# The other tile's attention probabilities computed with rows by key, and row sums by products with ones

**Profiler page.** One profiled execution on the slowest core, in us unless ns is written; L12 is line 12 of the kernel. 1 busy time (PEld: TensorE's weight loads), 2 busy tenths in 40 slices (PEclk: granted clock), 3 DMA queues, 4 the chain that ended last, 5 costly groups with the idle time before them and its releaser, 6 DMA issues.

```text
span 124.4 us, 2223 instructions; the slowest of 8 cores (123.3 to 124.4 us)
## 1 busy us (share of the span) xinstructions
PE 117.3 (94%) x724; PEld 92.0 (74%) x724; DVE 83.2 (67%) x222; ACT 67.7 (54%) x162; POOL 55.1 (44%) x68
## 2 busy tenths in 40 slices
PE   6989999899999999999999999988999997999991
PEld 2354557488989898899999976654678785789991
DVE  0458599876678974544485489899646799675331
ACT  4045899968979631331426549899426533333310
POOL 7360969999979999994040010000302003600000
PEclk9999999999999999999999999999999999999999
DMA  3999899999972000000000000000000000000001
GB/s 70 195 319 295 291 346 322 288 320 358 323 207 81 3 8 0 0 0 0 0 5 0 0 0 3 5 0 0 0 0 5 0 3 0 0 0 0 5 0 42
DMA packets 3755, 10.87 MB, mean 87 GB/s; under 512 B 544, under 2 KB 1184, under 8 KB 3744
## 3 DMA queue, kind: packets, MB, share of 16 engines
q1 hardware_dynamic: 3456, 10.51, 27.1%
q10 hardware_dynamic: 288, 0.23, 1.0%
HBM read 10.60 MB, written 0.13 MB: 86 GB/s over the span
## 4 chain that ended last, share of the span: by engine, by line
PE 74%; DVE 12%; ACT 4%; issue 4%; DMA 3%; DVEq 0%
PE gu L749 39%; PE dn L749 21%; PE tr L865 6%; ACT probs L467 4%; DMA x_gate<-x_own 3%; PE job L749 3%; PE tr L749 2%; DVE neg_max L695 2%; DVE h L651 1%; DVE pt L704 1%; DVE cw L622 1%; PE job L800 1%; DVE gu L637 1%; DVE stats L523 1%; DVE small_sb L598 1%
## 5 line engine op out<-in xcount | busy, mean ns | idle before, releaser
L355 POOL TENSOR_TENSOR w_lo<-raw,w_hi 128x512 fp32r<-128x512 f32 x30 | 39.6, 1355 | 5.9 <-ACT w_hi L375 5.9
L749 PE MATMUL gu<-w_hi,xt_hi 128*128 128x512 f32 x64 | 26.8, 419 | 0.7 <-DVE h L651 0.5
L749 PE MATMUL gu<-w_lo,xt_hi 128*128 128x512 f32 x64 | 25.1, 392 | 0.0
L657 DVE TENSOR_TENSOR ht_lo<-tr,ht_hi 128x512 fp32r<-128x512 f32 x18 | 12.4, 690 | 13.0 <-ACT ht_hi L375 13.0
L749 PE MATMUL gu<-w_hi,xt_lo 128*128 128x512 f32 x64 | 19.8, 391 | 0.0
L375 ACT ACTIVATE ht_hi<-tr 128x512 fp32r<-128x512 f32 x18 | 10.8, 599 | 15.4 <-PE dn L749 12.1
L375 ACT ACTIVATE w_hi<-raw 128x1024 fp32r<-128x1024 f32 x18 | 18.8, 1059 | 0.3
L749 PE MATMUL dn<-w_hi,ht_hi 128*128 128x256 f32 x72 | 18.4, 289 | 0.0
L749 PE MATMUL dn<-w_lo,ht_hi 128*128 128x256 f32 x72 | 18.0, 282 | 0.0
L637 DVE TENSOR_TENSOR gu<-gu,cw 128x256 f32<-128x256 f32 x26 | 10.9, 429 | 7.4 <-ACT h L434 7.1
L749 PEld LDWEIGHTS gu<-w_hi,xt_hi 128*128 128x128 f32 x64 | 12.0, 188 | 4.1 <-DVE h L651 1.3
(11 more groups left out here) (200 smaller groups left out, 179.4 us busy)
## 6 DMA issues: line engine op xcount, KB each, us to landing
raw<-weights SPq DMA_DIRECT2D x18, 512.0 KB, 16.2
wqvk<-qvk_w SPq DMA_DIRECT2D x1, 400.0 KB, 18.0
wo_sb<-wo SPq DMA_DIRECT2D x1, 256.0 KB, 16.4
x_gate<-x_other ACTq DMA_DIRECT2D x1, 160.0 KB, 4.0
x_gate<-x_own SPq DMA_DIRECT2D x1, 128.0 KB, 3.9
bo_sb<-bo SPq DMA_DIRECT2D x1, 128.0 KB, 16.6
out_x<-x_gate SPq DMA_DIRECT2D x1, 128.0 KB, 1.7
sim_bd<-sim ACTq DMA_DIRECT2D x1, 64.0 KB, 6.5
```

What stands on the lines that cost most here:

```text
L355: ins = V.tensor_tensor(w_lo[:, c, cols], raw[:, c, cols], w_hi[:, c, cols].bitcast(f32), ALU.subtract)
L657: V.tensor_tensor(ht_lo[:, n % 2, :], tr_banks[n % 2][:], ht_hi[:, n % 2, :].bitcast(f32), ALU.subtract).then_inc(ht_ready, 1)
L749: return nc.tensor.matmul(out_, lhs, rhs, start=start, stop=stop, **kw)
```

**Timings so far.**

- time, median of 3 runs: 126.64 us (126.38 to 127.3)
- profiled execution: 126.53 us, span of its slowest core 124.4 us
- spans of the 8 cores: 123.3 to 124.4 us
- granted TensorE clock: 1.000 on all cores
- busy: PE, DVE, ACT, POOL: 117.3, 83.2, 67.7, 55.1 us
- chain that ended last: PE 74%, DVE 12%, ACT 4%, issue 4%, DMA 3%
- ScalarE copy of 128x512 (line 375): 599 ns
- attention stage, 72.00 to 91.50 us: PE busy 17.94, DVE 15.84, ACT 15.17 us
- 91.50 to 106.00 us: PE busy 13.52 of 14.50 us

**Reference program.**

```python
x = x + 0.5 * moe(layernorm(x))
x = x + attention(layernorm(x))
x = x + 0.5 * moe(layernorm(x))

def attention(x):                     # k, v: one head of 16; q: 16 heads of 16
    q = (x @ Wq).reshape(Bsz, Tlen, H, D)
    k, v = x @ Wk, x @ Wv
    scores = einsum('bihd,bjd->bhij', q, k) / sqrt(D)
    attn = softmax(where(j <= i, scores, -inf))
    return einsum('bhij,bjd->bihd', attn, v).reshape(Bsz, Tlen, C) @ Wo + bo

def moe(x):                           # 32 experts of 96, top 8 of a softmax, 4 rerouted by similarity
...
    for wgu, wd, cw in experts:
        g, u = split(x @ wgu.T, 2)
        y = y + (silu(g) * u) @ wd.T * cw[:, None]
```

**Patch.** The other tile's blocks are computed a second time with keys in the rows (ST): the products of k and q, and less the query's maximum, which is transposed to one row of four heads (MT), copied, and added by a product with rows of ones. One exponential over the block then writes what the product with v reads, with no transposes of P for that tile. Row sums no longer come from ScalarE's accumulator or VectorE's reduction: PV has a second set of products with ones. The own tile's result and sums are scaled by the transposed factor (FT), added to the other tile's, and the reciprocal is taken of the joined sums, 128x128. The mixture's transposes have one bank instead of two, small jobs have three own banks instead of two. Unit 12's gate is a silu instead of a tanh, unit 12 is weighed on VectorE, and ScalarE's second router steps come ahead of unit 12's gates. All orders are new.

```diff
@@ step orders: attention and second router @@
...
-    SC 0 0, SC 0 2, SC 0 1, SC 0 3,
-    FL 6, XT 3, PT 0 0, FL 7, PT 0 1, KT 1, KV 0, PT 0 2, PV 0 0, PV 0 1, SC 1 0, SC 1 1, FL 8, PT 0 3, SC 1 2, FL 9, PT 1 0,
-    SC 1 3, PV 0 2, PV 0 3, PT 1 1, FL 10, PV 1 0, PT 1 2, FL 11, RT 0, PT 1 3, PV 1 1, PV 1 2, RT 1, PV 1 3, OW 0, XO 0, XO
-    1, OW 1, GU 12 0, RL 1, GU 12 1, GU 13 0, GU 13 1, R2a 1, GU 14 0, R2b 1 0, GU 14 1, GU 15 0, GU 15 1, GU 16 0, TR 12, GU
...
+    SC 0 1, SC 0 0, SC 0 2, XT 3,
+    SC 0 3, KV 0, KT 1, PT 0 0, FL 6, PT 0 1, PV 0 0, SC 1 0, SC 1 1, PT 0 2, PV 0 1, MT 1 0, SC 1 2, PT 0 3, MT 1 1, ST 1 0,
+    MT 1 2, ST 1 1, FT 0, SC 1 3, PV 1 0, ST 1 2, PV 1 1, MT 1 3, PV 0 2, PV 0 3, ST 1 3, FT 1, PV 1 2, FL 7, PV 1 3, XO 0, FL
+    8, OW 0, FL 9, XO 1, OW 1, GU 12 0, RL 1, GU 12 1, GU 13 0, R2a 1, R2b 1 0, GU 13 1, GU 14 0, GU 14 1, GU 15 0, GU 15 1,
+    TR 12, GU 16 0, GU 16 1,
...
 ACT_STEPS
...
-    SC 0 0, SC 0
-    1, XF 3, SC 0 2, KT 1, PT 0 1, SC 0 3, SC 1 0, CM 0, SC 1 1, SC 1 2, CM 1, SC 1 3, PT 1 1, RT 0, PT 1 3, RT 1, XH 4, XF 4,
-    GU 12 0, RL 1, GU 12 1, GU 13 0, GU 13 1, R2a 1, GU 14 0,
...
...
+    XF 3, SC 0
+    0, SC 0 1, KT 1, SC 0 2, SC 0 3, PT 0 2, MT 1 0, CM 0, MT 1 1, ST 1 0, MT 1 2, ST 1 1, FT 0, CM 1, MT 1 3, ST 1 2, ST 1 3,
+    FT 1, XH 4, XF 4, RL 1, R2a 1, GU 12 0, GU 12 1, GU 13 0, GU 13 1, GU 14 0,
...
 DVE_STEPS
...
-    LNa 3, SC 0 0, LNb 3, SC 0 1, SC 0 2, RS 0 0, PT 0 0, RS 0 1, SC 0 3, KV
-    0, KT 1, PT 0 2, SC 1 0, SC 1 1, PO 0, SC 1 2, PT 0 3, SC 1 3, PT 1 0, PO 1, SM 0, PT 1 2, SM 1, PN 0, PA 0, PN 1, PA 1,
-    OWA 0, XL 4, LNa 4, RL 1, R1a 1, MU 12 0, MU 12 1, R1b 1, R1e 1, R1d 1, R1f 1, MU 13 0, MU 13 1, R2b 1 0, MU 14 0, R2x 1
-    0, R2c 1, MU 14 1, R2d 1, R2e 1, R2f 1, R2g 1, UC 15 0,
...
...
+    LNa 3, LNb 3, SC 0 0, SC 0 1, SC 0 2, KV 0, SC 0 3, PT 0 0, KT 1, PT 0
+    1, SC 1 0, SC 1 1, SC 1 2, PT 0 3, SC 1 3, OF 0, PN 0, PA 0, OF 1, PN 1, PA 1, OWA 0, XL 4, LNa 4, RL 1, R1a 1, R1b 1, R1d
+    1, R1e 1, R1f 1, MU 12 0, R2b 1 0, MU 12 1, R2x 1 0, MU 13 0, R2c 1, MU 13 1, R2d 1, MU 14 0, R2e 1, R2f 1, MU 14 1, R2g
+    1, CW 12, UC 15 0,
...
 POOL_STEPS
...
-    LNp 2, LNp 3, CS 0, CS 1, PM 0, PM 1, LNp 4, CW 12, CW 14, CW 13
...
+    LNp 2, LNp 3, CS 0, FW 0, CS 1, FW 1, LNp 4, CW 13, CW 14
@@ banks and lists @@
-OWN_BANKS, LENT = 2, ("gu0", "gu1", "gu2", "tr0", "tr1")
+OWN_BANKS, LENT = 3, ("gu0", "gu1", "gu2", "tr")
-TANH_UNITS = [0, 12]
+TANH_UNITS = [0]
-WEIGHED = {"D": [], "P": [0, 1, 12, 14, 13]}
+WEIGHED = {"D": [12], "P": [0, 1, 13, 14]}
-FILLS = [13, 2, 3, 2, 7, 1, 2, 1, 2, 4, 1, 1]
+FILLS = [13, 2, 3, 2, 7, 1, 2, 1, 1, 4]
-        tr_banks, dn_bank = [bank(f"tr{i}") for i in range(2)], bank("dn")
+        tr_bank, dn_bank = bank("tr"), bank("dn")
@@ gpsimd @@
-                elif name == "PM":
-                    drained(pool, ("RT", n))
-                    drained(pool, ("PV", OWN, 2 * n + 1))
-                    V.tensor_tensor(own_t[:, n, :], own_t[:, n, :], recip_t[:, n, OWN, :], ALU.mult).then_inc(own_scaled, 1)
+                    V.tensor_tensor(shift[:, heads], neg_max[:, OTHER, heads].bitcast(f32), neg_max[:, OWN, heads].bitcast(f32), ALU.subtract).then_inc(shift_ready, 1)
+                elif name == "FW":
+                    heads = slice(2 * HB * n, 2 * HB * (n + 1))
+                    pool.wait_ge(factor_ready, n + 1)
+                    wide = factor[:, heads].rearrange("p (b a) -> p a b", b=2)[:, :, :, None].to_broadcast([P, HB, 2, D])
+                    V.tensor_copy(factor_wide[:, heads, :].rearrange("p (a b) d -> p a b d", b=2), wide).then_inc(wide_ready, 1)
@@ scalar @@
+                elif name == "MT":
+                    filled(act, step)
+                    copy(max_rows[:, rows_of(*step[1:]), :], job_bank(step)[0:HB, 0:P]).then_inc(drained_sem(step), 1)
+                elif name == "ST":
+                    t, c = step[1:]
+                    filled(act, step)
+                    p_free(act, t, c)
+                    nc.scalar.activation(pt[:, c, :], job_bank(step)[:], ACT.Exp).then_inc(drained_sem(step), 1)
-                elif name == "RT":
+                elif name == "FT":
                     filled(act, step)
-                    copy(recip_t[:, n].rearrange("p t n -> p (t n)"), job_bank(step)[:, 0:2 * P]).then_inc(drained_sem(step), 1)
+                    copy(factor_t[:, n, :], job_bank(step)[:, 0:P]).then_inc(drained_sem(step), 1)
@@ vector @@
-                elif name == "PO":
+                    V.tensor_copy(pt[:, c, :], job_bank(step)[:]).then_inc(drained_sem(step), 1)
+                elif name == "MT":
+                    filled(dve, step)
+                    V.tensor_copy(max_rows[:, rows_of(*step[1:]), :], job_bank(step)[0:HB, 0:P]).then_inc(drained_sem(step), 1)
+                elif name == "OF":
                     last = ("PV", OWN, 2 * n + 1)
                     filled(dve, last)
-                    V.tensor_copy(own_t[:, n, :], job_bank(last)[:, 0:P]).then_inc(drained_sem(last), 1)
-                elif name == "RS":
-                    t, c = step[1:]
-                    drained(dve, ("SC", t, c))
-                    V.tensor_reduce(row_sum[:, t, HB * c:HB * (c + 1)], probs[:, c % 2], AX, ALU.add).then_inc(row_summed, 1)
-                elif name == "SM":
-                    heads = slice(2 * HB * n, 2 * HB * (n + 1))
-                    dve.wait_ge(factor_ready, n + 1)
-                    if SUMMED:
-                        dve.wait_ge(row_summed, sum(s[0] == "RS" for s in DVE_STEPS[:DVE_STEPS.index(step)]))
-                    drained(dve, ("SC", OTHER, 2 * n))
-                    drained(dve, ("SC", OTHER, 2 * n + 1))
-                    def by_pair(ap):
-                        return ap.rearrange("p (b a) -> p a b", b=2)[:, :, :, None].to_broadcast([P, HB, 2, D])
-                    wide = [recip[:, t, heads, :].rearrange("p (a b) d -> p a b d", b=2) for t in (OWN, OTHER)]
-                    link(V.tensor_tensor(total[:, heads], row_sum[:, OWN, heads], factor[:, heads], ALU.mult))
-                    link(V.tensor_tensor(total[:, heads], total[:, heads], row_sum[:, OTHER, heads], ALU.add))
-                    link(V.reciprocal(total[:, heads], total[:, heads]))
-                    link(V.tensor_copy(wide[OTHER], by_pair(total[:, heads])))
-                    V.tensor_tensor(wide[OWN], wide[OTHER], by_pair(factor[:, heads]), ALU.mult).then_inc(recip_ready, 1)
+                    drained(dve, ("FT", n))
+                    V.tensor_tensor(joined[:, n], job_bank(last)[:, 0:2 * P].rearrange("p (s q) -> p s q", s=2),
+                                    factor_t[:, n, None, :].to_broadcast([P, 2, P]), ALU.mult).then_inc(drained_sem(last), 1)
                 elif name == "PN":
                     last = ("PV", OTHER, 2 * n + 1)
                     filled(dve, last)
-                    drained(dve, ("RT", n))
-                    V.tensor_tensor(attn_t[:, n * P:(n + 1) * P], job_bank(last)[:, 0:P], recip_t[:, n, OTHER, :], ALU.mult).then_inc(drained_sem(last), 1)
+                    drained(dve, ("PV", OWN, 2 * n + 1))
+                    V.tensor_tensor(joined[:, n], job_bank(last)[:, 0:2 * P].rearrange("p (s q) -> p s q", s=2), joined[:, n], ALU.add)\
+                        .then_inc(drained_sem(last), 1)
                 elif name == "PA":
                     drained(dve, ("PV", OTHER, 2 * n + 1))
-                    dve.wait_ge(own_scaled, n + 1)
-                    mine = attn_t[:, n * P:(n + 1) * P]
-                    V.tensor_tensor(mine, mine, own_t[:, n, :], ALU.add).then_inc(attn_ready, 1)
+                    link(V.reciprocal(joined[:, n, 1, :], joined[:, n, 1, :]))
+                    V.tensor_tensor(attn_t[:, n * P:(n + 1) * P], joined[:, n, 0, :], joined[:, n, 1, :], ALU.mult).then_inc(attn_ready, 1)
@@ tensor @@
-                    if n >= 2:
-                        pe.wait_ge(ht_ready, n - 1)
+                    if n >= 1:
+                        pe.wait_ge(ht_ready, n)
...
+                elif name == "MT":
+                    t, c = step[1:]
+                    pe.wait_ge(max_ready, rows_of(t, c) + 1)
+                    nc.tensor.transpose(job_bank(step)[0:HB, 0:P], neg_max[:, t, HB * c:HB * (c + 1)].bitcast(f32), ident[:]).then_inc(job_filled, 1)
+                elif name == "ST":
+                    t, c = step[1:]
+                    drained(pe, ("QT", c // 2))
+                    drained(pe, ("KT", t))
+                    dst = claim(step)
+                    by_head = dst[:].rearrange("p (w b n) -> p w b n", w=2, b=2)
+                    if t == OWN:
+                        pe.wait_ge(hide_ready, 1)
+                        mm(dst[:].rearrange("p (a n) -> p a n", a=HB), ident_b[:], hide[:, None, :].to_broadcast([P, HB, P]),
+                           True, False, skip_group_check=True)
+                    for b in range(2):
```

(97 more changed lines are left out.)

45 lines of the change are left out of this document (15 added, 30 removed).

**Outcome.** Change in run time: +3.6%.

| | before | after |
|---|---|---|
| time, median | 126.60 us | 131.48 us |
| ratio, 95% interval | | 1.036 (1.030 to 1.043) |
| span of the profiled execution's slowest core | 124.4 us | 130.0 us |
| granted TensorE clock of the 8 cores | 1.000 on all | 0.985 to 0.987 on six, 1.000 on two |
| busy PE, DVE, ACT, POOL | 117.3, 83.2, 67.7, 55.1 us | 122.4, 81.0, 63.3, 55.0 us |

In some executions, of the kernel before too, one or a few cores had a clock of 0.81 to 0.96 and the launch took 10 to 20 us longer; the medians count such executions (131.20 us after without the one that was of this kind), the ratios and intervals do not.

What follows compares the result with a forecast made beforehand. The prediction took VectorE's maxima and the chain behind them to bound the attention, and full gate banks the second router. Sum: 126.6 - 1.2 (attention) + 1.0 (router) = 126.4 us, range 124.9 to 128.2.

Steps and rivals of the forecast that it cites:

- strongest way to a slower kernel: Second router and attention: table load lands behind the one-hot copy, attention gains nothing, 128.3 us; slower by over 1% 0.26.
- The router's order: Second router: TensorE waits 1.5 to 2 us ahead of its fourth product, earlier cw returns 0.9; net loss 1.0 us.
- the wait of 0.90 us for weighed hidden values: Second router: TensorE's present 0.9 us wait, since cw comes at 104.6 us; the earlier cw gives it back.
- The attention: Attention stage: last maximum near 84.4 us as now, end about 89 us instead of 90.25, so 1.2 us earlier.
- The path behind it: Attention's end: transposed maxima 0.6, scores 0.8, exponential 0.7, products 0.7, sum 0.4, reciprocal 0.5 to 0.9, product 0.3 us.
- The reciprocal: Attention's end: last reciprocal, now 128 wide, estimated at 0.5 to 0.9 us; 8 columns took 0.20 us.
- The single transpose bank: Mixture's transposes: one bank costs nothing much, since a product lies between most transposes.

**Why the prediction was wrong.**

Forecast was no change, 126.4 us within 124.9 to 128.2; measured was 131.48 us against 126.60, 4.9 us more. The main cause is the place of ScalarE's table load in the second router: it stands behind the one-hot copy (ScalarE's copy of the flipped one-hots of the chosen experts), TensorE runs out of gate banks and idles 0.41 and 1.80 us, and on most cores its clock then falls to half. (The gate banks are the three PSUM banks that the gate and up products are written to; a table load brings in the table of ScalarE's next function, here the silu.) With the load moved 2.0 us earlier by one dummy silu, and nothing else touched, the kernel took 128.19 us: 3.3 us of the 4.9. The rest is the attention, 1.44 us, and the single transpose bank, 0.5 us, less some 0.2 us that the router's order gives once its load is hidden (router and last stage 30.4 us with the dummy, 30.1 before, of which 0.54 is the bank). The stages meant here are the attention, from ScalarE's first copy of the transposed q to its copy of the second mixture's input; the router, from there to the first transpose of unit 12; and the last stage, from there to the last down product.

The forecast missed by 5.1 us, and this divides otherwise than the loss, by stage times about so: 2.6 us are the attention, forecast to gain 1.2 and measured to lose 1.44 us; 1.6 us the clock, which was not in the sum; 0.5 us the transpose bank, put at nothing; and 0.2 us the router's order. As its strongest way to a slower kernel the forecast named a table load behind the one-hot copy and no gain in the attention, 128.3 us, with no working for that figure. Both came, but the attention lost time as well, and the clock and the bank came on top, so this way too ends below what was measured.

**The router's order, forecast to cost 1.0 us net.** Right in mechanism and size. A wait of 1.5 to 2 us ahead of TensorE's fourth gate and up product of the second mixture was forecast, and 1.80 us was measured, with 0.41 us more ahead of a small product in front of it; the wait of 0.90 us for weighed hidden values, forecast to go, is gone. Given to the old kernel alone, the new order cost 1.2 us on cores at full clock (31.3 against 30.1 us). The load took 1.28 us and stood 0.02 us behind the copy's end. The Trainium skill, "ScalarE: Activation LUTs", section "Step-by-step: what each stage is for", says that the compiler places such a load right before the activation that needs it; by that rule it comes behind the copy, and the trace agrees. Its section "What ACT_TABLE_LOAD costs" gives about 1283 ns, which the trace also has, and another 1380 ns of drain, which the trace does not show: the gate's silu began 0.01 us after the load's end. With that drain TensorE would have waited about 3.2 us, by an estimate from that page, where it waited 1.80 us.

**The clock, which the prediction left out.** The forecast counted a wait of TensorE as its own length and nothing for what follows; that term, put at nothing without a reason, is a step that failed. On six of the eight cores the granted clock fell to 0.50, that is 1.2 instead of 2.4 GHz, once the wait was over, for about 3 us. Two windows of core 0 of the changed kernel, after its idle stretch, and one of core 4, which kept its clock (the column behind the five engines is the granted clock):

```profile
101.00:102.00 1.00, 1.00 (x4) 0.78 (x3) 1.00 (x3) 0.00 (x0) 0.00 (x0) 0.50 0.00 0
102.00:103.00 1.00, 1.00 (x4) 0.81 (x3) 0.93 (x6) 0.00 (x0) 0.00 (x0) 0.50 0.00 0
```

```profile
101.00:102.00 1.00, 1.00 (x6) 0.82 (x5) 1.00 (x4) 0.00 (x0) 0.00 (x0) 1.00 0.00 0
```

Four matmuls in a microsecond instead of six. The router stage took 16.6 us there and 15.0 us on the cores at full clock: 1.6 us. That it is the idle time in this stage was shown by filling it: with seven fills in the same wait the clock stayed at 0.998 or more on all cores, the stage took 15.0 us on all of them, and the kernel 130.14 us. The old kernel with the new router order alone lost its clock on 3 of 8 cores, so the new attention isn't needed for it; why the changed kernel loses it so much more often (20 of 24 cores against 13 of 32) was not settled. Nor is an idle stretch the only way to it: with half of the attention's products with ones left out, the clock of two cores fell to 0.50 inside the attention, after more than 4 us in which TensorE read as busy all the time.

**The attention, forecast to gain 1.2 us.** This is the step that failed most. It lost 1.44 us, 20.18 instead of 18.74 us on every core. The forecast followed VectorE's maxima and put the last at 84.4 us, with 4.0 to 4.4 us of work behind it (its terms give an end at 88.4 to 88.8 us, which it called about 89). The last maximum was nearly right: ready at 85.5 us on core 6, whose attention began 0.9 us late, so only 0.2 us behind the forecast. The path behind it was not: it took 7.0 us. The transposed maximum and its copy took 1.8 us where 0.6 was allowed, the scores 1.7 instead of 0.8, the products with v and ones 1.1 instead of 0.7; the exponential, the sum, the reciprocal and the last product took 2.4 us together, where 1.9 to 2.3 was allowed. Each of the three steps that ran long is TensorE's and stood in its queue behind other blocks' products, the last of them behind a fill as well. The forecast never summed TensorE's own work, where the change puts it: scores a second time, products of maxima and rows of ones, and a second set of products in every block. In the attention stage TensorE was busy 17.25 of 18.75 us before and 20.03 of 20.18 us after: 2.8 us of work were added where 1.5 us were free, and the stage grew by 1.4 us. That TensorE's work sets the length was shown by taking some away: with half of the products with ones left out, the attention took 19.45 us, 0.7 us less for 1.0 us of matmuls. What ScalarE was spared, 4.2 us in this stage, was off the path. No kernel was run without the fills near the stage's end (six of 512 columns in bf16); by the rows they can account for some 0.4 us of it at most, an estimate: 0.2 us for the fill ahead of the last product with v, and 0.18 us between the end of the attention output and the product that reads it.

**The reciprocal, forecast at 0.5 to 0.9 us.** It took 0.95 us, a little over the upper bound. With a copy of 0.23 us in its place the attention kept its length, since four fills on TensorE run beside it, and the product behind them started 19.53 us into the stage with either. A term of about the right size was hidden by the fills; without them the reciprocal would be on the path, and what it would cost there was not run.

**The single transpose bank, forecast to cost "nothing much".** This step failed too, by 0.5 us. True up to unit 14, where products lie between the transposes; false at the end, where only down products do. The timelines of core 4, before and after, around the last two transposes:

```profile
114.93 0.60 PE L865 MATMUL tr<-ident,h 128*128 128x128 f32 x4
115.19 0.60 ACT L375 ACTIVATE ht_hi<-tr 128x512 fp32r<-128x512 f32 x1 [1.27 <-PE dn L749]
115.82 0.69 DVE L657 TENSOR_TENSOR ht_lo<-tr,ht_hi 128x512 fp32r<-128x512 f32 x1 [1.18 <-ACT ht_hi L375]
...
116.80 0.60 PE L865 MATMUL tr<-ident,h 128*128 128x128 f32 x4
```

```profile
119.31 0.63 PE L861 MATMUL tr<-ident,h 128*128 128x128 f32 x4
119.97 0.60 ACT L385 ACTIVATE ht_hi<-tr 128x512 fp32r<-128x512 f32 x1 [1.53 <-PE tr L861]
120.60 0.69 DVE L671 TENSOR_TENSOR ht_lo<-tr,ht_hi 128x512 fp32r<-128x512 f32 x1 [1.44 <-ACT ht_hi L385]
...
121.44 0.63 PE L861 MATMUL tr<-ident,h 128*128 128x128 f32 x4
```

From one transpose to the next it was 1.87 us, TensorE's own work; it is now 2.13 us: transpose, copy and subtraction in a row before the bank is free. Twice 0.26 us. The changed kernel with the old router order kept this loss (last stage 15.86 against 15.28 us), and the old kernel with two banks and the new order did not have it (router and last stage 31.3 us, against 31.8 us in the changed kernel). The order of the transposes and down products there is new too, and goes with the bank in both runs; the second bank was not put back by itself. That it is the bank is read from the timeline: the subtraction that frees it ends at 121.29 us and the next transpose starts at 121.44 us, its weight load after 0.25 us of idle time.

**What to carry to other kernels.**

When a change moves work from one engine to another, sum the receiving engine's work over the stage first: TensorE, busy 92% of the attention here, had 1.5 us of room for 2.8 us of work, and a chain that looks short is then as long as that engine's queue. When an order is changed around a function that needs another table, look where the load lands, and put a dummy of that function into the last idle time of ScalarE ahead of it. Count an idle stretch of TensorE of about 2 us with what the clock may take after it, here 1.6 us on most cores; fills in an unavoidable wait gave that back here. Before two kernels are compared on one core, compare when the stage began on it: core 6 began 0.9 us later here, which looks like a late maximum and is none. And when a step is replaced to learn its cost, look what else runs beside it: the fills beside the reciprocal end with it, so replacing one alone shows nothing.

**What the runs showed of the hardware.**

A gap of 0.41 and 1.80 us with a product of 0.46 us between them halved the granted clock for some 3 us on some cores and not on others in the same execution, with the same instructions; the time of the launch is that of a core where it did. The waits of before, 0.90 us the longest behind the attention, left it at 1.000. On two cores the clock fell to 0.50 with no idle stretch ahead of it, inside the attention with half of the products with ones left out; the attention then took 20.91 us against 19.45 us on the cores at full clock. A reciprocal of 128x128 on VectorE took 0.95 us and a copy of the same size 0.23 us, while at 128x8 the reciprocal took 0.20 us.
